# Five batches of bias loaded from another queue, and five steps moved in a decoder layer's hand-written order

## The chip, the cores and the metric

One core of one Trainium2 chip. The metric is the time in device microseconds. The kernel before takes 363.01 us, the median of 3 runs (362.93 to 364.16).

## The reference, cut to what matters

A decoder layer of three parts over x of shape (16 batches, 128 tokens, 128 features), each with a normalised input and a residual:

```python
x = x + self_attention(layernorm(x))                      # 16 heads of 8, causal, q = k = v = input
x = x + cross_attention(layernorm(x), ctx_1024, bias=fside_Bx16xSxS2_0, Wq.., Wk.., Wv.., Wo..)
x = x + ffn_layer(layernorm(x), ...)

def cross_attention(h, ctx, bias, ...):
    scores = einsum('bhtd,bhsd->bhts', q, k) + bias       # bias: (16, 16, 128, 128) f32, 1 MB a batch
    probs = softmax(scores); attn = einsum('bhts,bhsd->bhtd', probs, v)
    return attn.reshape(B, T, E) @ Wo.T + bo

def ffn_layer(x, ...):
    hn = layernorm(x) * ln1_g + ln1_b
    x = x + (softmax(q k / sqrt(8)) v) @ wo + bo          # attention over hn, 16 heads
    hn2 = layernorm(x) * ln2_g + ln2_b
    idx = argmax(hn2 @ gate_w + gate_b)                   # one of 8 experts for each token
    return x + expert[idx](hn2)                           # relu(hn2 @ w1 + b1) @ w2 + b2
```

## The kernel before

All of it is f32 and hand-scheduled: one instruction stream for each engine, written out in slots, with semaphores between the streams. There is one slot for each batch of each layer: b = 0 to 15 self attention, 16 to 31 cross attention, 32 to 47 the attention of the FFN layer; batches are prepared in pairs, q = b // 2. After the slots come the gates and the expert tiles. Each engine runs its own list of a slot strictly in order, so a step that waits holds up all that stands behind it on its engine.

How a pair q is normalised, four steps on four engines:

- DVE `norm_stats(q)` (L1195): mean and variance of the two batches into `meanvar`.
- POOL `inverse_deviation(q)` (L426): `vareps`, the power -1/2 into `rstd`, and `shift`.
- ACT `normalise(q)` (L1015): writes `xn`; it waits for `shift`.
- PE `transposes(q)` (L674). For a self pair ACT then copies it to `kT` (`take_selfT`, L1044), and POOL multiplies that by the lane mask into `q_lane` (`self_queries`, L463) and copies `xn` into `vaug` (`self_values`, L497). For a cross or FFN pair there follow `take_hT`, `qk_products`, `take_qk`, and on POOL `masked_keys` (`k_lane`, L469).

One slot b of self attention on PE: the scores of b (`self_scores`, "row products"), `add_outputs(b - 1)`, `out_transposed(b - 2)`, and in slots 1, 2, 3, 5, 7 and 9 the `transposes` of pairs 2, 3, 4, 5, 6 and 7; pair 8 (the first cross pair) in slot 10, pair 9 in slot 12, pair 10 in slot 14. On DVE: the causal mask of the second half of b (`mask_second_half`, L1282), then `attention(b - 2)` (L1301: `rowsum_inv`, `att`, and the residual into `x_sb`, L1315). On ACT: the first half of exp of b, the copy `take_out(b - 1)` (`outT`), the second half of exp, then in odd slots `take_selfT`, in even ones `normalise(q + 3)`. Slots 10, 12 and 14 have this `normalise` ahead of both exps (`early`, L1122). On POOL, in odd slots: `inverse_deviation(q + 4)`, `self_queries(q + 3)`, `self_values(q + 3)`; from slot 11 on `cross_residuals(q + 3)` (L505) in place of the last two.

Cross attention needs two slots of lead for the row maxima. PE computes the scores of b + 2 (`score_maxes`); DVE adds the bias (`row_maxes`, FIRST_STEP, L1264, which sets `s_mfree`) and takes the maxima (LAST_STEP, L1271), each for half of the heads; POOL subtracts the maxima (`subtract_maxes`, L479); PE transposes the result back into PSUM (`cross_scores`), ACT takes exp. The scores of all layers go through three pairs of PSUM banks in fixed turns (`pair_turns`, L73): the first half of the scores of b + 1 for the maxima takes the pair that the second half of those of b had, so `score_maxes(b + 1)` cannot start before the FIRST_STEP of (b, second half). In the two slots 14 and 15 (`BOTH_SUMS_FIRST`) DVE does the FIRST_STEP of both halves at the slot's start, and the second half's LAST_STEP later, for slot 14 even in slot 15.

`norm_stats(q + 4)` stands near the end of the odd slots, but for pairs 8, 9 and 10 in the even slots 8, 10 and 12 (`NORM_STATS_AT`). `ffn_residuals(q)` (L511) prepares `y_sb` from `x_sb`, `meanvar` and `rstd`: of pair 16 at the end of slot 27, of pair 17 at the end of slot 30 (`LATE_RESIDUALS`), of pair 18 in slot 31, and so on in odd slots.

Loads: SP issues x, the weights and then the bias of batches 0 to 4 (slots 16 to 20) into the five buffers `bias_in`, then eight of the sixteen 1 MB writes that clear the routed rows (`CLEAR_EARLY`), and between them `ctx_in`. The bias of the later slots is issued by ACT (`load_bias`, L1081), between the two exps of slots 16 to 26.

## Time and profile before

| | |
|---|---|
| time of the profiled execution | 363.01 us |
| span, first to last instruction | 361.3 us |
| busy: PE, POOL, DVE, ACT | 296.9, 252.4, 262.8, 200.9 us |
| share of the span: PE, POOL, DVE, ACT | 82, 70, 73, 56 % |
| share of the span in the chain that ended last: PE, POOL, DVE, ACT, issue | 32, 28, 12, 1, 11 % |
| mean granted TensorE clock | 0.974 of full speed |
| DMA traffic | 50.19 MB, mean 139 GB/s |

The span has 1.7 us around it that the records do not cover. Slots 0 to 15 run from about 7 to 76 us, slots 16 to 31 to about 190 us, the FFN slots to about 290 us, the expert tiles fill the rest. "Idle before" in a row is the time in which the engine had nothing to run just ahead of it, and what released it. ACTq and SPq are the issues of DMAs by ACT and SP. Engine times in rows overlap a little where an engine starts the next instruction before the last has drained.

### The profile page before, as it was taken

The numbers are of one execution on the slowest core, as the hardware profiler recorded it, in microseconds if no ns is written. First come the engines' busy times: TensorE is split into PE (matmuls) and PEld (weight loads), VectorE is DVE, ScalarE is ACT, GpSimd is POOL, SyncE is SP. The second block draws the span as 40 slices with busy tenths as digits, with TensorE's granted clock in tenths as the row PEclk, the third lists the DMA queues.
The fourth block names the chain that finished last, engine by engine and source line by source line (L and its number), as shares of the span: only waits on it lengthen the run. The fifth ranks groups of instructions, "written<-read, shape, count | busy, mean of one in ns | idle before, by whom it ended". The sixth has DMA issues, their size and how long they took to land.

```text
span 361.3 us, 10169 instructions
## 1 busy us (share of the span) xinstructions
PE 296.9 (82%) x3450; PEld 198.5 (55%) x3459; DVE 262.8 (73%) x673; ACT 200.9 (56%) x393; POOL 252.4 (70%) x359
## 2 busy tenths in 40 slices
PE   1888889768889999998978978888888964999993
PEld 0344445336556666666644544444444543899992
DVE  5568865798989989998655557576776588567782
ACT  3687787444555646555544735664554732565551
POOL 7896464269899988999997964857755564445544
PEclk9999999998999999999999999999999995799999
DMA  6599997012597887832112999735100111455100
GB/s 183 160 293 313 286 317 236 15 38 80 149 233 158 221 185 174 215 34 22 24 16 23 238 316 305 264 117 218 35 16 31 45 47 49 129 155 142 48 26 4
DMA packets 69186, 50.19 MB, mean 139 GB/s; under 512 B 36093, under 2 KB 50816, under 8 KB 69136
## 3 DMA queue, kind: packets, MB, share of 16 engines
q1 hardware_dynamic: 57600, 26.43, 30.2%
q10 hardware_dynamic: 10032, 19.96, 17.9%
q0 software_dynamic: 1504, 3.16, 2.6%
q8 instruction: 29, 0.48, 0.6%
q14 instruction: 21, 0.17, 0.2%
HBM read 28.48 MB, written 21.50 MB: 138 GB/s over the span
## 4 chain that ended last, share of the span: by engine, by line
PE 32%; POOL 28%; DVE 12%; issue 11%; DMA 1%; ACT 1%; SPq 0%; POOLq 0%; DVEq 0%; ACTq 0%
PE pair_banks L663 22%; POOL biased L483 15%; PE work_bank L663 5%; POOL k_lane L460 4%; DVE rowmax L1279 2%; POOL rstd L437 2%; DVE att L1310 2%; POOL x_sb L508 1%; DVE rowsum_inv L1304 1%; DVE pair_banks L1286 1%; PE work_bank L666 1%; POOL y_sb L516 1%; POOL shift L442 1%; PE small_bank L663 1%; PE small_bank L666 1%
## 5 line engine op out<-in xcount | busy, mean ns | idle before, releaser
L1064 ACT ACTIVATE probs<-pair_banks 128x1024 f32<-128x1024 f32 x96 | 97.9, 1024 | 52.6 <-PE pair_banks L666 36.1
L483 POOL TENSOR_TENSOR biased<-biased,rowmax 128x1024 f32<-128x1024 f32 x32 | 60.5, 1898 | 16.5 <-DVE rowmax L1271 16.3
L663 PE MATMUL work_bank<-probs,vaug 128*32 128x128 f32 x1472 | 50.6, 279 | 1.7 <-DVE vaug L1249 1.2
L663 PEld LDWEIGHTS work_bank<-probs,vaug 128*32 128x32 f32 x1472 | 38.0, 111 | 18.2 <-issue 13.6
L1279 DVE TENSOR_REDUCE rowmax<-pair_banks 128x8 f32<-128x1024 f32 x32 | 38.9, 1216 | 12.1 <-PE pair_banks L663 12.0
L1264 DVE TENSOR_TENSOR biased<-pair_banks,bias_in 128x1024 f32<-128x1024 f32 x32 | 38.7, 1214 | 8.3 <-PE pair_banks L663 4.9
L663 PE MATMUL pair_banks<-k_lane,qT 32*128 32x512 f32 x256 | 36.5, 639 | 4.1 <-DVE rowmax L1279 1.9
L663 PE MATMUL pair_banks<-q_lane,kT 32*128 32x512 f32 x256 | 37.3, 652 | 3.1 <-DVE biased L1264 1.7
L549 POOL DMA_INDIRECT out<-biased x23 | 22.6, 981 | 24.4 <-DVE biased L1444 23.1
L666 PE MATMUL pair_banks<-ident,biased 128*128 128x128 f32 x256 | 35.0, 280 | 5.6 <-DVE biased L1264 3.8
L666 PEld LDWEIGHTS pair_banks<-ident,biased 128*128 128x128 f32 x256 | 27.4, 141 | 21.5 <-issue 12.1
L1271 DVE TENSOR_REDUCE rowmax<-biased 128x8 f32<-128x1024 f32 x32 | 38.8, 1213 | 0.5
L1070 ACT COPY outT<-work_bank 128x256 f32<-128x256 f32 x46 | 17.1, 371 | 28.0 <-PE work_bank L663 27.6
L460 POOL TENSOR_TENSOR k_lane<-kT,in_lane 128x1024 f32<-128x1024 f32 x16 | 30.3, 1894 | 1.7 <-ACT kT L1054 1.7
L1286 DVE TENSOR_TENSOR pair_banks<-pair_banks,causal 128x1024 f32<-128x1024 f32 x16 | 19.7, 1228 | 15.5 <-PE pair_banks L663 15.5
L663 PE MATMUL pair_banks<-xn,probs 128*128 128x128 f32 x184 | 25.8, 288 | 0.0
L663 PE MATMUL pair_banks<-bias_in,probs 128*128 x184 | 24.8, 278 | 0.6 <-issue 0.4
L663 PEld LDWEIGHTS pair_banks<-xn,probs 128*128 128x128 f32 x184 | 24.0, 204 | 0.0
L1023 ACT ACTIVATE xn<-x_sb,shift,rstd 128x128 f32<-128x128 f32 x48 | 21.0, 487 | 5.4 <-POOL shift L442 5.4
L538 POOL DMA_INDIRECT routed_rows<-rows_out,position_i x16 | 16.3, 1021 | 10.5 <-DVE position_i L1357 7.6
L663 PEld LDWEIGHTS pair_banks<-bias_in,probs 128*128 128x128 f32 x184 | 22.4, 192 | 1.5 <-issue 1.4
L437 POOL TENSOR_TENSOR rstd<-vareps,minus_half 128x2 f32<-128x2 f32 (+1 forms) x24 | 19.8, 823 | 2.0
(204 smaller groups left out, 551.4 us busy)
## 6 DMA issues: line engine op xcount, KB each, us to landing
routed_rows<-cleared SPq DMA_DIRECT2D x8, 1028.0 KB, 14.5
routed_rows<-cleared ACTq DMA_DIRECT2D x8, 1028.0 KB, 6.7
bias_in<-in_w SPq DMA_DIRECT2D x16, 256.0 KB, 9.4
biased<-routed_rows SPq DMA_DIRECT2D x23, 128.5 KB, 2.2
ctx_in<-in_ctx SPq DMA_DIRECT2D x8, 128.0 KB, 6.0
att_scratch<-att SPq DMA_DIRECT2D x16, 64.0 KB, 4.6
att_rows<-att_scratch SPq DMA_DIRECT2D x16, 64.0 KB, 3.9
x_sb<-in_x SPq DMA_DIRECT2D x1, 640.0 KB, 4.8
```

The source lines that it names most:

```text
L437: nc.gpsimd.tensor_tensor(rstd[:, i, 0:kinds, :].rearrange("p k s -> p (k s)"), vareps[:, 0:kinds, :].rearrange("p k s -> p (k s)"), minus ...
L460: return nc.gpsimd.tensor_tensor(dst, src.unsqueeze(1).to_broadcast([128, G, PAIR]), in_lane[:].unsqueeze(2).to_broadcast([128, G, PAIR]), ...
L483: nc.gpsimd.tensor_tensor(v, v, rowmax[:, b % 2, 8 * half:8 * half + 8].unsqueeze(2).to_broadcast([128, 8, S]), ALU.subtract).then_inc(s_s ...
L549: nc.gpsimd.indirect_dma_start(out=out.rearrange("b s d -> (b s) d"), out_offset=bass.IndirectOffsetOnAxis(ap=tile_rows[:, i, 2 * D:WIDTH] ...
L663: return nc.tensor.matmul(o, lhsT, rhs, start=start, stop=stop, **kw)
L666: return nc.tensor.matmul(o, src, ident[:], start=True, stop=stop, is_transpose=True)
L1023: last = nc.scalar.activation(xn[:, i, s, :], x_sb[:, first + s, :], ACT.Identity, bias=shift[:, i, s:s + 1], scale=rstd[:, i, kind, s:s + 1])
L1064: nc.scalar.activation(probs[:, b % 2, 2 * half:2 * half + 2, :], pair("exp", b, half), ACT.Exp, scale=1.0 if layer(b) == CROSS else SCALE ...
L1264: nc.vector.tensor_tensor(biased[:, i, two, :], banks, bias_in[:, b % NBIAS, 8 * half:8 * half + 8, :].rearrange("p (g h) k -> p g (h k)", ...
L1271: nc.vector.tensor_reduce(peak, biased[:, i, two, :].rearrange("p g (h k) -> p (g h) k", k=S), AX.X, ALU.max).then_inc(s_rmax, 1)
L1279: nc.vector.tensor_reduce(peak, banks.rearrange("p g (h k) -> p (g h) k", k=S), AX.X, ALU.max).then_inc(s_mfree, 1)
L1286: nc.vector.tensor_tensor(banks, banks, causal[:].rearrange("p g k -> p (g k)").unsqueeze(1).to_broadcast([128, 2, G * S]), ALU.add).then_ ...
```

## The change

The bias of slots 16 to 20 is no longer issued by SP at the start: ACT issues it in slots 4, 6, 8, 10 and 12, between `take_out` and the second exp (`BIAS_AT`). `NORM_STATS_AT`, `BOTH_SUMS_FIRST` and `LATE_RESIDUALS` go. With that `norm_stats` of pairs 8, 9, 10 stands in slots 9, 11, 13; `normalise(8)` stands at the end of slot 10 and not at its start; the half of the maxima moved forward in slots 14 and 15 stands where every other slot has it; on POOL `inverse_deviation(q + 4)` now stands behind `self_queries`, `self_values`, `cross_residuals` or `ffn_residuals` of pair q + 3 in all odd slots (before, only in slots 17 to 25 and from 31 on); and `ffn_residuals` of pairs 16 and 17 stands ahead of the second `subtract_maxes` of slots 27 and 29.

```diff
--- before.py
+++ after.py
@@ -37,9 +37,7 @@
 
 PREPARED_AT = {1: 2, 2: 3, 3: 4, 5: 5, 7: 6, 9: 7}
 NORMED_AT = {0: 2, 1: 3}
-NORM_STATS_AT = {8: 8, 10: 9, 12: 10}
-BOTH_SUMS_FIRST = (FIRST_CROSS - 2, FIRST_CROSS - 1)
-LATE_RESIDUALS = {FIRST_FFN - 5: FFN_PAIR, FIRST_FFN - 2: FFN_PAIR + 1}
+BIAS_AT = {4: 16, 6: 17, 8: 18, 10: 19, 12: 20}
 SLOTS = NB - 2
 NORMS = {FIRST_FFN + 5 + 2 * g: g for g in range(5)}
 GATES = {b + 1: g for b, g in NORMS.items() if b + 1 < SLOTS}
@@ -390,9 +388,6 @@
             sp.dma_start(x_sb[:, 2:6, :], xr[:, 2:6, :]).then_inc(s_x[1], 16)
             sp.dma_start(x_sb[:, 6:B, :], xr[:, 6:B, :]).then_inc(s_x[2], 16)
             load_weights(0, len(weights))
-            for b in range(FIRST_CROSS, FIRST_CROSS + NBIAS):
-                sp.dma_start(bias_in[:, b % NBIAS, :, :],
-                             a["bias"][b - B].rearrange("h q k -> q h k")).then_inc(s_bias[b % NBIAS], 16)
 
             for b in range(NB + 1):
                 q = b // 2
@@ -616,24 +611,17 @@
                     masked_keys(q + 2)
                     if player(q + 2) == FFN:
                         masked_queries(q + 2)
-                norms_first = b < FIRST_CROSS or maxes and player(q + 3) == FFN
-                if b % 2 == 1 and q + 4 < NP and norms_first:
-                    inverse_deviation(q + 4)
-                if b % 2 == 1 and q + 3 < NP and player(q + 3) != FFN:
+                if b % 2 == 1 and q + 3 < NP:
                     if player(q + 3) == SELF:
                         self_queries(q + 3)
-                    (self_values, cross_residuals)[player(q + 3)](q + 3)
-                if b % 2 == 1 and q + 3 < NP and player(q + 3) == FFN and not maxes:
-                    ffn_residuals(q + 3)
-                if b % 2 == 1 and q + 4 < NP and not norms_first:
+                    (self_values, cross_residuals, ffn_residuals)[player(q + 3)](q + 3)
+                if b % 2 == 1 and q + 4 < NP:
                     inverse_deviation(q + 4)
                 if maxes:
                     subtract_maxes(b + 2, 1)
                 elif FIRST_FFN <= b + 2 < NB:
                     pool.wait_ge(s_dve_const, 4)
                     max_parts(b + 2)
-                if b in LATE_RESIDUALS:
-                    ffn_residuals(LATE_RESIDUALS[b])
                 if b == 2:
                     constants()
                 if b == 8:
@@ -1080,7 +1068,8 @@
 
             def load_bias(b):
                 i = b % NBIAS
-                act.wait_ge(s_mfree, 2 * (b - NBIAS - B) + 2)
+                if b - NBIAS >= FIRST_CROSS:
+                    act.wait_ge(s_mfree, 2 * (b - NBIAS - B) + 2)
                 nc.scalar.dma_start(bias_in[:, i, :, :],
                              a["bias"][b - B].rearrange("h q k -> q h k")).then_inc(s_bias[i], 16)
 
@@ -1119,7 +1108,7 @@
 
             for b in range(SLOTS):
                 q, c = b // 2, projected_first(b)
-                early = 10 <= b < FIRST_CROSS
+                early = 12 <= b < FIRST_CROSS
                 if early and b % 2 == 0:
                     normalise(q + 3)
                 if b < FIRST_FFN:
@@ -1129,7 +1118,9 @@
                 if b in CLEAR_LATE:
                     act.wait_ge(s_pool_const, 10)
                     clear_rows(nc.scalar, CLEAR_LATE[b])
-                if FIRST_CROSS <= b and b + NBIAS < FIRST_FFN:
+                if b in BIAS_AT:
+                    load_bias(BIAS_AT[b])
+                elif FIRST_CROSS <= b and b + NBIAS < FIRST_FFN:
                     load_bias(b + NBIAS)
                 if b < FIRST_FFN:
                     exponentials(b, 1)
@@ -1473,12 +1464,8 @@
                     last_stats(NORMS[b])
                 if maxes:
                     row_maxes(b + 2, 0, FIRST_STEP)
-                if b in BOTH_SUMS_FIRST:
-                    row_maxes(b + 2, 1, FIRST_STEP)
                 if b < FIRST_CROSS:
                     mask_second_half(b)
-                if b - 1 in BOTH_SUMS_FIRST and b in BOTH_SUMS_FIRST:
-                    row_maxes(b + 1, 1, LAST_STEP)
                 if 0 <= b - 2 < NB:
                     attention(b - 2)
                 if b == 4:
@@ -1513,13 +1500,10 @@
                     row_maxes(b + 2, 0, LAST_STEP)
                 if b % 2 == 0 and CROSS_PAIR <= q + 2 < NP and b < FIRST_FFN:
                     take_values(q + 2)
-                if b % 2 == 1 and q + 4 < NP and q + 4 not in NORM_STATS_AT.values():
+                if b % 2 == 1 and q + 4 < NP:
                     norm_stats(q + 4)
-                if b in NORM_STATS_AT:
-                    norm_stats(NORM_STATS_AT[b])
-                if maxes and b not in BOTH_SUMS_FIRST:
+                if maxes:
                     row_maxes(b + 2, 1, FIRST_STEP)
-                if maxes and not (b in BOTH_SUMS_FIRST and b + 1 in BOTH_SUMS_FIRST):
                     row_maxes(b + 2, 1, LAST_STEP)
                 if b % 2 == 0 and CROSS_PAIR <= q + 2 < NP and b >= FIRST_FFN:
                     take_values(q + 2)
```

## Rows read from the trace of the kernel before

**Rows 1.** Timeline, slots 1 to 3: start us, duration us, engine, instruction [idle before].

```profile
19.87 0.23 POOL L431 TENSOR_SCALAR vareps<-meanvar 128x2 f32<-128x2 f32 x1
...
20.14 0.42 ACT L1047 COPY kT<-small_bank 128x256 f32<-128x256 f32 x1
...
21.46 1.89 POOL L460 TENSOR_TENSOR q_lane<-kT,in_lane 128x1024 f32<-128x1024 f32 x1
...
21.54 0.88 ACT L1023 ACTIVATE xn<-x_sb,shift,rstd 128x128 f32<-128x128 f32 x2 [0.98 <-POOL shift L442]
...
23.23 0.35 ACT L1070 COPY outT<-work_bank 128x256 f32<-128x256 f32 x1
...
23.30 0.59 POOL L501 COPY vaug<-xn 128x128 f32<-128x128 f32 x2
...
24.40 0.37 ACT L1047 COPY kT<-small_bank 128x256 f32<-128x256 f32 x1
```

**Rows 2.** Timeline, slot 9 to 10: kT of pair 7 and its lane mask.

```profile
46.44 0.37 ACT L1047 COPY kT<-small_bank 128x256 f32<-128x256 f32 x1
...
46.89 1.89 POOL L460 TENSOR_TENSOR q_lane<-kT,in_lane 128x1024 f32<-128x1024 f32 x1 [0.80 <-ACT kT L1047]
```

**Rows 3.** Timeline, slots 10 to 14: pairs 8 and 9, exp of 14.

```profile
49.41 0.44 PE L666 MATMUL work_bank<-ident,xn 128*128 128x128 f32 x2
...
50.15 0.48 DVE L1210 BATCH_NORM_STATS2 stats<-x_sb 128x6 f32<-128x128 f32 x2
...
51.00 0.23 POOL L431 TENSOR_SCALAR vareps<-meanvar 128x2 f32<-128x2 f32 x1 [1.75 <-DVE meanvar L1214]
...
53.60 0.29 DVE L1315 TENSOR_TENSOR x_sb<-x_sb,att 128x128 f32<-128x128 f32 x1
...
58.19 0.25 PEld L666 LDWEIGHTS work_bank<-ident,xn 128*128 128x128 f32 x2
...
66.67 1.02 ACT L1064 ACTIVATE probs<-pair_banks 128x1024 f32<-128x1024 f32 x1 [1.99 <-PE pair_banks L663]
```

**Rows 4.** Timeline, slots 14 to 16: maxima, bias sums, subtraction.

```profile
69.77 1.14 PE L663 MATMUL pair_banks<-k_lane,qT 32*128 32x512 f32 x8
...
70.00 0.48 DVE L1249 TENSOR_TENSOR vaug<-small_bank,rows 128x128 f32<-128x128 f32 x2
...
71.01 2.36 DVE L1264 TENSOR_TENSOR biased<-pair_banks,bias_in 128x1024 f32<-128x1024 f32 x2 [0.53 <-PE pair_banks L663]
...
76.02 1.90 POOL L483 TENSOR_TENSOR biased<-biased,rowmax 128x1024 f32<-128x1024 f32 x1 [2.11 <-DVE rowmax L1271]
...
76.47 1.59 DVE L1315 TENSOR_TENSOR x_sb<-x_sb,att 128x128 f32<-128x128 f32 x1
...
82.16 1.09 PE L666 MATMUL pair_banks<-ident,biased 128*128 128x128 f32 x8 [3.79 <-DVE biased L1264]
...
85.63 1.90 POOL L483 TENSOR_TENSOR biased<-biased,rowmax 128x1024 f32<-128x1024 f32 x1
```

**Rows 5.** Timeline, slot 16: add_outputs(15) after the wait.

```profile
83.98 1.94 PE L663 MATMUL work_bank<-probs,vaug 128*32 128x128 f32 x32
```

**Rows 6.** Windows: busy us of each engine, granted clock, DMA share, GB/s.

```profile
84.00:85.00 1.00, 1.00 (x21) 0.93 (x24) 0.97 (x4) 1.00 (x3) 1.00 (x1) 0.50 0.00 0
```

**Rows 7.** Timeline, slots 27 to 32: residuals, normalise(18), max_transposed(33).

```profile
162.28 1.59 POOL L516 TENSOR_SCALAR y_sb<-x_sb,meanvar,rstd 128x128 f32<-128x128 f32 x2
...
163.96 0.88 POOL L522 TENSOR_TENSOR y_sb<-y_sb,rows 128x128 f32<-128x128 f32 x2
...
176.44 0.88 ACT L1023 ACTIVATE xn<-x_sb,shift,rstd 128x128 f32<-128x128 f32 x2 [0.16 <-POOL shift L442]
...
190.34 0.21 PE L789 MATMUL small_bank<-identb,maxparts 128*128 128x128 bf16 x1 [1.77 <-POOL maxparts L494]
```

**Rows 8.** Issues of a bias load by ACT: ns min/median/max.

```profile
L1084 ACTq DMA_DIRECT2D bias_in<-in_bias x11: 693/694/897, 78.3 to 147.9; - x11
```

**Rows 9.** The same by SP.

```profile
L394 SPq DMA_DIRECT2D bias_in<-in_bias x5: 870/3213/4152, 9.9 to 23.2; - x5
```

## The prediction, made before the changed kernel ran

> **What bounds the kernel now.** I read the page first: PE is busy for 82% of the span, POOL 70, DVE 73, ACT 56, and the chain that ended last is made of PE (32%), POOL (28%) and DVE (12%). No engine bounds all of it, so I read the timeline of slots 1 to 3, where the new order first acts, then slots 9 to 18 and 27 to 32, then the issues of the bias loads. The reader should see three things. In self attention the streams are tied by hand-overs, and ACT already waits 0.98 us for `shift` of pair 4 [rows 1]. In slots 14 to 16 DVE and POOL wait for each other [rows 4]. At the entrance of the FFN layer POOL is what PE waits for, 1.77 us [rows 7].
>
> **Change 1: on POOL the lane mask and the copy go ahead of the inverse deviation (slots 1 to 15).** No work is added, the order alone costs. Before: `vareps` at 19.87, ACT starts `normalise(4)` 1.67 us later, at 21.54 [rows 1]. Only then comes the mask `q_lane` at 21.46, followed by the copy, which ends at 23.30 + 0.59 = 23.89: 2.43 us for the two. In the new order the mask of pair 3 waits for its `kT`, ready at 20.14 + 0.42 = 20.56. With a hand-over of 0.08 us (kT ends at 46.44 + 0.37 = 46.81, mask at 46.89 [rows 2]): 20.56 + 0.08 + 2.43 + 1.67 = 24.74 for `normalise(4)`, 3.20 us late.
>
> ACT is in order, and behind `normalise(4)` stand both exps of slot 3, `outT` and `kT` of pair 4. These run without a gap in the rows: from 21.54 to 24.40 + 0.37 = 24.77, 3.23 us [rows 1]. So a ring closes: normalise(q), exps, kT(q), mask(q), copy(q), inverse(q + 1), normalise(q + 1), of 3.23 + 0.08 + 2.43 + 1.67 = 7.41 us for two slots. PE, DVE and the other slot's exps fit beside it. The ring turns four times: `normalise(8)` at 24.74 + 4 x 7.41 = 54.38. `transposes(8)` stands in slot 10 on PE, and pair 8 is normalised only at the end of that slot: 54.38 + 0.88 + 0.05 = 55.31, against 49.41 [rows 3]: **+5.9 us**. This contains what the old order lost in the same stretch. The four early loads of change 4 fall into it too.
>
> **Change 2: `norm_stats` of pairs 9 and 10 one slot later.** Pair 9: the residual of batch 9 starts 53.60 - 49.41 = 4.19 us after `transposes(8)` and takes 0.29; the statistics now follow it; POOL starts 51.00 - 50.15 = 0.85 us after they do [rows 3], ACT 1.67 us later. 55.31 + 4.19 + 0.29 + 0.85 + 1.67 = 62.31 for `normalise(9)`, which stands ahead of the exps of slot 12. `outT` follows 23.23 - 21.54 = 1.69 us later and takes 0.35 [rows 1], then PE transposes pair 9: 64.4 against 58.19 [rows 3], **+6.2 us in all**, only 0.3 more, as PE had to do the rest of slots 11 and 12 anyway. Pair 10: the same delay falls into the 1.99 us that ACT is idle ahead of exp of slot 14 [rows 3]; I cost it at nothing, and at up to 1 us if that cover is short.
>
> **Change 3: the maxima of slots 14 and 15 in the ordinary order.** I leave the 6.2 us out here. The bias sum takes 2.36 / 2 = 1.2 us [rows 4]. The second half's sum of slot 16 now comes after `vaug`, at 70.00 + 0.48 = 70.5, and ends at 71.7. `score_maxes(17)` needs its banks: 71.7 against 69.77, 1.9 us late. The maxima of that half (1.2 us) leave slot 15's way to `x_sb`, so batch 13's residual is at 77.4 against 76.47, and it is no longer held: before it took 1.59 us and ended at 78.06, just after POOL's subtraction (76.02 + 1.90 = 77.92), where an undisturbed one takes 0.29 [rows 3, 4]. So that detour is nearly paid back by 79. Then the second half of slot 17 (sum and maxima) is done at 81.9, the sum of slot 18 at 83.1, `cross_scores(16)`'s second half at 83.2 against 82.16, and batch 14's residual, at 83.8, meets POOL's next subtraction (83.2 to 85.1) and is held to 85.3; the maxima, 1.2 us, end at 86.5, and POOL subtracts at 86.6 against 85.63 [rows 4]: **+1.0 us**. Bounds: 0, if the hold goes the other way, and 4, if the banks' waits add up instead of hiding in each other. I take 1.0, the value of the rows.
>
> The Trainium skill (SBUF — State Buffer, on its two physically separate sides) says that a DVE instruction with two SBUF inputs and a GpSimd one that reads SBUF exclude each other for their whole duration. The 1.59 us row beside the subtraction agrees. By that rule the residuals of slots 4, 6 and 8, which meet the old mask, go free with the new order; the ring hides them, so the sum is the same by it.
>
> **Change 4: five bias loads on ACT.** ACT issues a load in 0.69 us (0.90 at most) [rows 8], 0.35 of it beside `outT`. In slots 4 to 10 ACT has 4.2 us from `kT(q)` to `normalise(q + 1)` (0.08 + 2.43 + 1.67) and about 2.0 us of work, plus about 0.9 of waits for PE: some 1.3 us are free and cover it. In slot 12 the second exp ends about as PE needs it. Cost 0. The other end is SP's issue, 3.21 us in the middle and 4.15 at most [rows 9], while the loads before it were still under way; see the rivals. What it frees (SP and the transfers of the first 27 us) nobody waits for in the timeline of slots 0 to 3: gain 0.
>
> The skill (DMA: Bandwidth & Descriptors, "Issuing engines are not separate DMA queues") says that loads from SP and ACT interleave on the same engines, so the bias will share with the clearing writes; a later landing costs nothing, as each load has five slots or more.
>
> **Change 5: `ffn_residuals` of pairs 16 and 17 earlier, the inverse behind them.** POOL's total is the same. Slot 27: `shift(17)` comes 2.5 us later (1.59 + 0.88 [rows 7]), about when ACT gets to it: 0. Slot 29: `normalise(18)` at 176.44 already waits 0.16 us for POOL, so it slips by 2.5, and with it PE, which stands behind it. But at 190.34 PE waits 1.77 us for POOL anyway [rows 7]: 2.5 - 1.8 = 0.7 at most; DVE in turn no longer waits for `y_sb` of pair 17. Between 0 and 0.7 (2.5 without the cover) I take **+0.5 us**.
>
> **Sum.** 6.2 + 1.0 + 0.5 = 7.7 us. The profiled execution took 363.01 us, 1.7 over its span, and is the median itself: 363.0 + 7.7 = **370.7 us**. The FFN slots and the expert tiles are not touched.
>
> **Rivals.**
> - *PE's clock falls.* In the new order PE is idle from about 51.4 to 55.3, 3.9 us. Before, after an idle stretch of 3.79 us [rows 4], the granted clock stood at 0.50 at 84 us, 1.2 of 2.4 GHz [rows 6], and `add_outputs(15)` took 1.94 us [rows 5], twice as long. There it lay beside POOL's work; in slot 11 the same would lie on the path: two or three pieces at about 1 us more, +2: 372.7.
> - *ACT's issue is held by full queues.* The clearing writes run at the same time. At SP's 3.21 us [rows 9], less 0.35 and the 1.3 free, each of slots 4, 6, 8, 10 adds 1.6: +6, 377. Against it: ACT has only one load in the queue and 7.4 us between two.
> - *The ring does not close, and the held residuals win: faster.* Place: DVE in slots 4 to 17. The old order costs 1.59 - 0.29 = 1.3 us at batch 13's residual and about 0.8 us for the statistics of pair 8 ahead of a mask that PE waits for. If `normalise` had 2.43 us of slack, only the gain would be left: 363.0 - 2.1 = 360.9. It decides at a slack of 2.4 us; the 0.98 us that ACT already waits [rows 1] speaks against it.
> - *The ring closes once.* If kT were early enough in later pairs, only the first 3.2 us would stay, less the 2.1 gained: 364.1.
> - *Slots 14 to 17 at the upper end (4 us):* 373.7.
>
> **How the numbers follow.** Forecast 0.62, alone 368.5 to 372.5; the clock 0.15; the held issue 0.08; slots 14 to 17 0.07; the ring once 0.04; faster 0.04. From 366.5 to 375 leaves out about the last two and the held issue. What can be told from no change is 0.5%, 1.8 us: 361.2 to 364.8. Faster 0.03, same 0.04 (the ring once, and a part of the faster case), slower 0.93.
>
> **What would show it.** In the timeline after: `q_lane` of pair 3 ahead of `vareps` of pair 4; ACT idle ahead of `xn` by about 3 us in slot 2, and again in slots 4, 6, 8 and 10; `normalise` of pairs 4 to 8 7.4 us apart; `transposes(8)` near 55.3 after an idle PE; the same stretch offset by about 6 us in slots 12 to 14, 7 in slot 18, 7.7 at the FFN layer's start and to the end. ACTq issues near 0.7 us show change 4 right, issues over 1.5 us wrong. If `normalise(4)` starts before 23 us, the main step is wrong; if the offset in slot 14 is below 4 us, the ring is.

## The result, and the profile after

The kernel after took 378.98 us (median of 4 runs, 377.07 to 379.77) beside 363.59 us for the kernel before (4 runs, 362.93 to 366.86): a ratio of 1.0366, 95% interval 1.0322 to 1.0409. The prediction was 370.7 us, range 366.5 to 375.0. The sign was right; of the 13 us by that ratio, 7.7 were forecast. A later repeat (e13 below) gave 377.41 beside 365.81, ratio 1.0325 [1.0292, 1.0358].

The page of the profile after, a row of part 2: the granted clock in 40 slices of 9.4 us.

```profile
PEclk9998998986999999999969999999999996599997
```

Before, this row reads 9999999998999999999999999999999995799999. The fourth, seventh, ninth and twenty-first digits fell and the tenth is deeper. The pair near the end was there already; the last digit fell from 9 to 7, inside the expert tiles.

I measure delay by the start of one exp in both traces. Before, the first exp of slot 14 starts at 66.67 us [rows 3], that of slot 18 at 96.55 and that of slot 33 at 198.73. After, the timeline of ACT has them here:

```profile
75.73 1.02 ACT L1052 ACTIVATE probs<-pair_banks 128x1024 f32<-128x1024 f32 x1 [0.64 <-PE pair_banks L651]
...
108.75 1.03 ACT L1052 ACTIVATE probs<-pair_banks 128x1024 f32<-128x1024 f32 x1 [2.28 <-PE pair_banks L654]
...
213.59 1.02 ACT L1052 ACTIVATE probs<-pair_banks 128x1024 f32<-128x1024 f32 x1
```

So the delays are 9.06, 12.20 and 14.86 us, where the prediction had 6.2, 7.2 and 7.7. From there to the end little is added: the whole span is 15.2 us longer (376.5 against 361.3). Three terms were too small: slots 3 to 14 (9.1 against 6.2), slots 14 to 18 (3.1 against 1.0), the FFN entrance (2.7 against 0.5).

The timeline after, slots 2 to 10, answers to [rows 1 to 3]:

```profile
20.82 1.89 POOL L455 TENSOR_TENSOR q_lane<-kT,in_lane 128x1024 f32<-128x1024 f32 x1 [0.85 <-ACT kT L1035]
...
23.27 0.23 POOL L426 TENSOR_SCALAR vareps<-meanvar 128x2 f32<-128x2 f32 x1
...
25.07 0.88 ACT L1011 ACTIVATE xn<-x_sb,shift,rstd 128x128 f32<-128x128 f32 x2 [4.33 <-POOL shift L437]
...
26.09 0.41 PE L654 MATMUL small_bank<-ident,xn 128*128 128x128 f32 x2 [3.18 <-ACT xn L1011]
...
32.52 0.88 ACT L1011 ACTIVATE xn<-x_sb,shift,rstd 128x128 f32<-128x128 f32 x2
...
40.48 0.87 ACT L1011 ACTIVATE xn<-x_sb,shift,rstd 128x128 f32<-128x128 f32 x2
...
48.20 0.88 ACT L1011 ACTIVATE xn<-x_sb,shift,rstd 128x128 f32<-128x128 f32 x2 [0.48 <-POOL shift L437]
...
55.73 0.88 ACT L1011 ACTIVATE xn<-x_sb,shift,rstd 128x128 f32<-128x128 f32 x2 [0.87 <-POOL shift L437]
...
56.75 0.41 PE L654 MATMUL work_bank<-ident,xn 128*128 128x128 f32 x2 [3.49 <-ACT xn L1011]
...
57.74 1.73 PE L651 MATMUL pair_banks<-q_lane,kT 32*128 32x512 f32 x8
...
59.40 1.94 PE L651 MATMUL work_bank<-probs,vaug 128*32 128x128 f32 x32
```

These lines show the ring: the mask of pair 3 is ahead of `vareps` of pair 4, ACT waits for `shift` (4.33 us in the first turn; ahead of 32.52 and 40.48 it does not wait at all), and `normalise` of pairs 4 to 8 starts at 25.07, 32.52, 40.48, 48.20 and 55.73, so 7.45, 7.96, 7.72 and 7.53 us apart (forecast 7.41). By then PE has stood idle for 3.49 us, and the pieces behind that are slow: `add_outputs` takes 1.94 us where an undisturbed one takes 1.08.

The windows after (us, busy of PE, PEld, DVE, ACT, POOL, granted clock, DMA share, GB/s), beside [rows 6]:

```profile
28.00:30.00 2.00, 2.00 (x36) 1.38 (x32) 1.23 (x1) 1.32 (x3) 1.62 (x1) 0.50 1.04 369
58.00:60.00 2.00, 2.00 (x20) 0.62 (x20) 0.39 (x1) 0.52 (x2) 0.00 (x0) 0.54 1.03 303
84.00:86.00 2.00, 2.00 (x24) 0.68 (x20) 0.49 (x1) 0.62 (x1) 0.83 (x1) 0.50 0.03 8
86.00:88.00 2.00, 2.00 (x27) 1.29 (x20) 0.87 (x2) 1.12 (x3) 0.00 (x0) 0.50 0.00 0
92.00:94.00 2.00, 2.00 (x12) 0.78 (x9) 1.52 (x2) 0.00 (x0) 1.73 (x5) 0.57 0.00 0
193.00:196.00 3.00, 3.00 (x14) 1.27 (x13) 0.74 (x2) 0.56 (x1) 3.00 (x3) 0.50 0.00 0
```

A clock of 0.50 is 1.2 of 2.4 GHz. In all these windows PE is busy the whole time, and neither DVE nor ACT is; that suggests, but does not show, that the low clock is on the path. The timeline shows what was ahead of each. The first followed PE's 3.18 us of idle up to 26.09 and the second its 3.49 us, both above. For the others PE was idle for 1.83 us up to 80.73, 2.35 up to 91.75 and 2.59 up to 192.39:

```profile
80.73 1.14 PE L651 MATMUL pair_banks<-k_lane,qT 32*128 32x512 f32 x8 [1.83 <-DVE biased L1255]
...
85.27 1.94 PE L651 MATMUL work_bank<-probs,vaug 128*32 128x128 f32 x32
...
91.75 1.60 PE L651 MATMUL pair_banks<-k_lane,qT 32*128 32x512 f32 x8 [2.35 <-DVE biased L1255]
93.27 1.97 PE L654 MATMUL pair_banks<-ident,biased 128*128 128x128 f32 x8
...
191.20 0.88 ACT L1011 ACTIVATE xn<-x_sb,shift,rstd 128x128 f32<-128x128 f32 x2 [2.71 <-POOL shift L437]
192.39 0.69 PE L654 MATMUL work_bank<-ident,xn 128*128 128x128 f32 x2 [2.59 <-ACT outT L1058]
...
193.43 2.09 PE L651 MATMUL pair_banks<-k_lane,qT 32*128 32x512 f32 x8
```

My theory from here: the order costs about what the prediction worked out, and each new wait of PE is paid a second time, as the pieces behind it run at half clock. The rival: the order alone costs it all, and the low clock changes nothing.

The Trainium skill (TensorE: Matmul & The Clock Gate, "HAM oscillation — how this bites in real kernels") tells of a kernel that starts cold after every single wait of its loop and so pays the clock's fall again and again. These rows agree, with waits for other engines in place of its waits for DMA: five such stretches of half clock between 20 and 200 us, one before.

### The profile page after: what moved, and what is told of

Read it like the earlier page. It is cut to its first block, busy times and chain, and to the rows that moved or that the text cites. A ratio compares the mean times of both kernels' runs of the same rounds, so it can differ in the third digit from the quotient of the medians.

```text
span 376.5 us, 10169 instructions
## 1 busy us (share of the span) xinstructions
PE 307.1 (82%) x3450; PEld 204.1 (54%) x3459; DVE 260.5 (69%) x673; ACT 200.4 (53%) x398; POOL 252.8 (67%) x359
## 4 chain that ended last, share of the span: by engine, by line
PE 44%; DVE 17%; issue 12%; POOL 7%; ACT 4%; DMA 1%; ACTq 0%; SPq 0%; DVEq 0%; POOLq 0%
PE pair_banks L651 25%; PE work_bank L651 8%; DVE biased L1255 5%; PE pair_banks L654 4%; DVE rowmax L1270 3%; POOL biased L478 2%; PE work_bank L654 2%; DVE att L1301 2%; ACT xn L1011 2%; PE small_bank L654 1%; DVE rowsum_inv L1295 1%; DVE rowmax L1262 1%; PE small_bank L651 1%; ACT outT L1058 1%; PE small_bank L777 1%
## 5 line engine op out<-in xcount | busy, mean ns | idle before, releaser
L651 PE MATMUL work_bank<-probs,vaug 128*32 128x128 f32 x1472 | 52.3, 285 | 2.8 <-issue 1.5
L651 PEld LDWEIGHTS work_bank<-probs,vaug 128*32 128x32 f32 x1472 | 39.2, 113 | 21.5 <-issue 17.3
L651 PE MATMUL pair_banks<-k_lane,qT 32*128 32x512 f32 x256 | 37.9, 662 | 7.5 <-DVE biased L1255 5.1
L651 PE MATMUL pair_banks<-q_lane,kT 32*128 32x512 f32 x256 | 39.7, 693 | 2.4 <-DVE biased L1255 1.5
L654 PEld LDWEIGHTS pair_banks<-ident,biased 128*128 128x128 f32 x256 | 29.5, 148 | 18.4 <-issue 13.3
L654 PE MATMUL pair_banks<-ident,biased 128*128 128x128 f32 x256 | 37.0, 290 | 1.8
L455 POOL TENSOR_TENSOR q_lane<-kT,in_lane 128x1024 f32<-128x1024 f32 x8 | 15.1, 1892 | 15.5 <-ACT kT L1035 12.1
```

Of the source, the lines that this page charges most:

```text
L455: return nc.gpsimd.tensor_tensor(dst, src.unsqueeze(1).to_broadcast([128, G, PAIR]), in_lane[:].unsqueeze(2).to_broadcast([128, G, PAIR]), ...
L651: return nc.tensor.matmul(o, lhsT, rhs, start=start, stop=stop, **kw)
L654: return nc.tensor.matmul(o, src, ident[:], start=True, stop=stop, is_transpose=True)
```

## The experiments

### Each part alone

All four start from the kernel before. Change 1 alone (e1), only the order on POOL in slots 1 to 15:

```diff
-norms_first = b < FIRST_CROSS or maxes and player(q + 3) == FFN
+norms_first = maxes and player(q + 3) == FFN
```

> The kernel before with one part of the change: in slots 1 to 15 POOL does the lane mask and the copy of pair q + 3 ahead of the inverse deviation of pair q + 4. Theory A (order alone, PE at full clock all along): the ring of 7.4 us closes, normalise of pairs 4 to 7 comes at 24.7, 32.1, 39.6 and 47.0 us, and as pair 8 is here normalised ahead of the exps of slot 10, the kernel is 7 us slower. Theory B (order, and PE's clock falls after the longer idle stretches that the ring makes): the same ring, but at least one fall of the granted clock before 60 us, and 9 to 11 us slower. Theory C (most of the loss is elsewhere): under 4 us slower.

Measured: 376.04 us (373.01 to 376.53), ratio 1.0305 [1.025, 1.036]. This part makes most of the loss: slot 14 is 11.2 us late, more than in the kernel after. With only this part changed, `normalise(8)` still stands ahead of `outT` of slot 10, and `transposes(8)`, which needs both, starts at 58.19 after 4.34 us of idle; in the kernel after at 56.75.

Change 3 alone (e2):

```diff
-BOTH_SUMS_FIRST = (FIRST_CROSS - 2, FIRST_CROSS - 1)
+BOTH_SUMS_FIRST = ()
```

> The kernel before with one part of the change: the second half's bias sum of slots 14 and 15 in its ordinary place. Theory A: +1.0 us, at most 1.5, and no more falls of the clock between 70 and 90 us than before (one). Theory B: PE's idle stretches ahead of the score products of slots 15 and 16 bring a second fall of the clock onto the path, +2.5 to 3.5 us.

Measured: 367.36 us (365.89 to 370.5), 1.0071 [1.0031, 1.011], so 2.2 us by the medians, between the two theories. In the profiled execution, the slowest of the seven (370.5 us), the delay grows by 3.3 us from slot 14 to slot 18, and the clock is at 0.50 twice between 70 and 90 us, from 74 to 81 and from 84 to 88, as Theory B has it.

Change 5 alone (e3):

```diff
-LATE_RESIDUALS = {FIRST_FFN - 5: FFN_PAIR, FIRST_FFN - 2: FFN_PAIR + 1}
+LATE_RESIDUALS = {}
-norms_first = b < FIRST_CROSS or maxes and player(q + 3) == FFN
+norms_first = b < FIRST_CROSS
-if b % 2 == 1 and q + 3 < NP and player(q + 3) == FFN and not maxes:
+if b % 2 == 1 and q + 3 < NP and player(q + 3) == FFN:
     ffn_residuals(q + 3)
```

> The kernel before with one part of the change: ffn_residuals of pairs 16 and 17 in slots 27 and 29, ahead of the inverse deviation and of the second subtraction. Theory A: +0.5 us, as PE waits for POOL 12 us later anyway. Theory B: PE idles 2.6 us ahead of the transposes of pair 18, the clock falls there, and the kernel is 2.5 to 3 us slower.

Measured: 366.69 us (365.25 to 367.78), 1.0069 [1.0029, 1.0109]; nothing until slot 30, 2.5 us more from there to slot 33 and no more after it, behind an idle stretch of 2.62 us. That is Theory B by the place and the fall of the clock; by the medians the loss is 1.5 us, less than its 2.5 to 3.

Change 4 alone (e4), the `BIAS_AT` part of the diff:

```diff
+BIAS_AT = {4: 16, 6: 17, 8: 18, 10: 19, 12: 20}
...
+if b in BIAS_AT:
+    load_bias(BIAS_AT[b])
```

> The kernel before with one part of the change: the bias of slots 16 to 20 issued by ACT in slots 4 to 12 instead of by SP at the start. Theory A: each issue of 0.7 us is covered, within 0.5 us of before. Theory B (the issue keeps ACT's next instruction back by 0.7 to 1.4 us, and without the ring there is no slack to hide it): 1 to 3 us slower, with the second exp of slots 4, 6 and 8 started later behind each issue. Theory C (freeing the first 27 us of transfers helps): faster by 0.5 us or more.

Measured: 365.46 us (363.78 to 367.68), 1.0014 [0.9982, 1.0047]: no difference that the runs can tell, though the interval leaves room for 1.7 us. In the kernel after, the issues take (ns min/median/max):

```profile
L1073 ACTq DMA_DIRECT2D bias_in<-in_bias x16: 702/704/1282, 30.5 to 160.1; - x16
```

The median is near that of [rows 8], and even the longest is far from the 3.21 us in the middle of [rows 9]. That one, 1.28 us in slot 6 of the kernel after, kept the exp behind it back by 1.41 us. The time fits Theory A. The trace of e4 fits Theory B's mechanism in part: the second exp of slot 4 starts 0.71 us later behind its issue, and slot 9 is 1.1 us late before any fall of the clock (1.38 less the 0.25 that are there from slot 0). Outside the ring a cost of up to some 1 us is thus neither shown nor excluded by the times.

Change 2 alone (e5):

```diff
-NORM_STATS_AT = {8: 8, 10: 9, 12: 10}
+NORM_STATS_AT = {}
-early = 10 <= b < FIRST_CROSS
+early = 12 <= b < FIRST_CROSS
```

> The kernel before with change 2 alone: the statistics of pairs 9 and 10 behind the residual of their slot, and those of pair 8 back at the ordinary place. Theory A (the order alone is paid, as in the prediction's step 2): at most +0.3 us to slot 14, nothing in slots 0 to 8, so 365.2 to 365.8 us beside a kernel before at 365.2. Theory B (every delay of normalise(9) leaves PE idle ahead of transposes(9) and its clock falls there): the offset of the exps jumps by 1 to 2 us more in slots 12 and 13, and the time is 366.5 to 367.5. Theory C: pair 8's statistics leave the way of a mask that PE waits for, 0.5 to 1 us faster.

Measured: 367.28 us (365.89 to 368.46), 1.0066 [1.0035, 1.0097], slot 14 3.25 us late. Theory B, but at another place than I had put it: PE waits 1.98 us for `normalise(8)`, ahead of `transposes(8)`, not of pair 9's.

The kernel after without change 1 (e7):

```diff
+if b % 2 == 1 and b < FIRST_CROSS:
+    inverse_deviation(q + 4)
 if b % 2 == 1 and q + 3 < NP:
     ...
-if b % 2 == 1 and q + 4 < NP:
+if b % 2 == 1 and q + 4 < NP and b >= FIRST_CROSS:
     inverse_deviation(q + 4)
```

> The kernel after with change 1 undone alone: the inverse deviation is ahead of the mask and the copy again in slots 1 to 15, all else is new. Theory A (the parts add up: from the single parts +2.2 for the sums, +1.5 for the residuals, +0.3 for the bias loads, 0 to 0.5 for the statistics): 369.2 to 369.7 us beside a kernel before at 365.2, and the ring of normalise(4) to (8) is gone, normalise(4) starts at 21.5. Theory B (the other parts cost only because the ring has eaten the slack): 365 to 367. Theory C (without the ring the late statistics become the wait of slots 11 to 13): over 371.

Measured: 370.12 us (369.09 to 372.79), 1.0158 [1.0095, 1.0221]; `normalise(4)` is back at 21.81. The time is nearest to Theory A, but the parts don't add up freely: by their ratios, 1 to 5 alone give 3.05 + 0.66 + 0.71 + 0.14 + 0.69 = 5.25%, and together 3.25 to 3.66%. Changes 1 and 2 both make `transposes(8)` late, and a common delay is paid once; what the overlap is worth was not measured by itself.

### The same orders with PE's idle stretches filled

The filler is a matmul whose result nobody reads, written into a bank that is free or that the next real matmul overwrites, in front of that matmul's wait:

```diff
+def fill(bk, count):
+    for _ in range(count):
+        mm(bk[:], identb[:], causal[:].rearrange("p g k -> p (g k)"))
 def transposes(q):
     ...
+    fill(bk, {4: 10, 8: 12}.get(q, 0))
     pe.wait_ge(s_xn, q + 1)
```

and likewise 8 ahead of `score_maxes(17)` and of `score_maxes(18)`, where the claim of the second bank pair now goes first, so that the fillers have a bank, and 10 ahead of `transposes(18)`. A claim is PE's wait until a bank has been let go. The kernel after with all of these (e6):

> The kernel after, with matmuls of 128x512 whose result nobody reads put on PE in the stretches where it stood idle: 10 ahead of transposes(4), 12 ahead of transposes(8), 8 ahead of score_maxes(17) and of score_maxes(18), 10 ahead of transposes(18). At 0.21 us each they take 1.7 to 2.6 us of idle stretches of 1.8 to 3.5 us, so they add little to the path. Theory A (the new order alone costs the 14 us, the low clock is a bystander): no change, 377 to 379 us. Theory B (order plus falls of PE's clock: about half of what the prediction missed is pieces that ran at half clock after these idle stretches): the rows of granted clock 0.50 in 20 to 200 us are gone, the exps of slot 14 are about 7 us late instead of 9.1, those of slot 18 about 8.5 instead of 12.2, and the time is 371 to 374 us.

Measured: 372.12 us (371.01 to 373.01), ratio to before 1.02 [1.0155, 1.0244], against 1.0325 [1.0292, 1.0358] for the same order unfilled (e13), each beside the kernel before on its own chip. The intervals don't meet: some 5 us go away by giving PE more work. That is Theory B. The windows of this kernel at the same times:

```profile
58.00:60.00 2.00, 1.88 (x39) 1.17 (x36) 1.47 (x2) 1.60 (x3) 0.00 (x0) 1.00 1.03 378
...
84.00:86.00 2.00, 2.00 (x10) 1.14 (x10) 1.97 (x5) 1.57 (x3) 0.19 (x1) 1.00 0.00 0
86.00:88.00 2.00, 1.06 (x7) 0.41 (x9) 1.93 (x5) 0.00 (x0) 2.00 (x2) 1.00 0.00 0
92.00:94.00 2.00, 1.30 (x28) 0.80 (x20) 2.00 (x5) 1.27 (x4) 0.65 (x2) 1.00 0.99 323
```

The clock is at 1.00 in all of them, and in every microsecond from 20 to 200 us. (A fall at 224 us, where nothing is filled, costs this execution 0.9 us behind slot 33.) And the ring stands in its timeline as the prediction drew it:

```profile
25.11 0.88 ACT L1020 ACTIVATE xn<-x_sb,shift,rstd 128x128 f32<-128x128 f32 x2 [4.32 <-POOL shift L437]
...
32.61 0.88 ACT L1020 ACTIVATE xn<-x_sb,shift,rstd 128x128 f32<-128x128 f32 x2 [1.21 <-POOL shift L437]
...
55.25 0.88 ACT L1020 ACTIVATE xn<-x_sb,shift,rstd 128x128 f32<-128x128 f32 x2 [1.50 <-POOL shift L437]
...
56.19 0.44 PE L654 MATMUL work_bank<-ident,xn 128*128 128x128 f32 x2 [1.14 <-ACT xn L1020]
```

Turns of 7.50 us, all released by `shift`. The repeat of the kernel after, on the chip of the three below (e13, no edit):

> The kernel after, unchanged, on the chip of the three runs below it, as their common measure. By its earlier runs: 377 to 379 us beside a kernel before at 365.1, so 12 to 13 us; if chips or executions differ enough to move the verdict, under 375.

Measured: 377.41 us (376.44 to 379.37), clock falls at the same five places.

Then each part alone, filled. Change 1: the first version (e11) had 14 fillers inside `transposes(8)`, behind its claim of the work bank, 10 ahead of `transposes(4)` and 14 ahead of the second half of `cross_scores(16)`.

> Change 1 alone (the new POOL order of slots 1 to 15), with unread matmuls in the idle stretches it showed: 10 ahead of transposes(4), 14 ahead of transposes(8), 14 ahead of the second half of cross_scores(16). Theory B (of its 11 us about 7 are the ring and 4 are pieces at half clock): slot 14 about 7 us late instead of 11.1, time 370 to 372 beside 376.0 without them. Theory A (the 11 us are the ring alone, so the prediction's 5.9 was a mis-sized ring): slot 14 still 10 to 11 us late and 374.5 or more.

Measured: 375.87 us (373.88 to 376.4), 1.0291 [1.025, 1.0333]. It looks like Theory A and tells nothing of it, as the timeline shows:

```profile
57.76 4.32 PE L663 MATMUL work_bank<-causal,identb 128*128 128x512 bf16 x13 [3.61 <-ACT outT L1078]
61.92 0.38 PE L666 MATMUL work_bank<-ident,xn 128*128 128x128 f32 x2
```

The claim waits for `outT`, so the fillers ran after the idle stretch, at half clock, and themselves put the transposes off to 61.92, 3.7 us later than in e1. So fillers by themselves gain nothing (375.87 us against 376.04 in e1); they have to run in the wait. With the 14 in front of the claim, in a bank that is free then, and the others as before (e14):

```diff
+if q == 8:
+    claim(PAIR_BANKS["exp", 11, 0])
+    fill(bank_of("exp", 11, 0), 14)
 claim(prep_name(q))
```

> Change 1 alone with unread matmuls again, but the 14 of slot 10 in front of the claim of the work bank (in the earlier try they stood behind it and delayed transposes(8) themselves). Theory B (ring 7 to 8 us, the rest clock): slot 14 is 7.5 to 8.5 us late instead of 11.1, the half-clock stretches at 56 and 94 us are gone, 371 to 372.5 us beside 376.0 without them. Theory A (the 11 us are order alone, because normalise(8) stands ahead of outT in this kernel and transposes(8) waits for both): slot 14 at 10.5 or more, 374 or more.

Measured: 370.45 us (368.93 to 370.88), 1.0118 [1.0085, 1.0152]; slot 14 is 8.0 us late instead of 11.2. The fillers at `cross_scores(16)` also take away the fall that the kernel before has at 83 us: slot 18 is 6.0 us late, 2.0 less than slot 14. So of the 5.6 us between e1 and e14 some 2 were never a cost of change 1. Change 2 with 7 fillers ahead of `transposes(8)` (e12):

> Change 2 alone (statistics of pairs 8 to 10 in the new places, normalise(8) at the end of slot 10), with 7 unread matmuls in the 1.98 us that PE waited ahead of transposes(8). Theory B (transposes(8) is 1.5 us late by the order, the rest of the 3.2 us is a fall of the clock): slot 14 about 1.5 us late, 365.5 to 366.5 us. Theory A (order alone): slot 14 still 3.2 us late, 367.3 us.

Measured: 365.46 us (364.93 to 366.66), 1.0005 [0.9979, 1.003]; slot 14 late by 1.4 us, not 3.2. Change 3 with 8 ahead of `score_maxes(17)` and (18) each (e15):

> Change 3 alone with 8 unread matmuls ahead of score_maxes(17) and 8 ahead of score_maxes(18), where PE was idle 1.83 and 2.81 us. Theory B (the order costs the 1.0 us of the prediction or less, the fall after the idle stretch the other 2.3): slot 18 at most 1 us late against 3.3 in the version without them, the half clock at 74 to 81 and 84 to 88 us is gone, 364.5 to 366 us. Theory A (the order costs the 3.3): slot 18 still 3 us late, 367 to 368.

Measured: 366.42 us (365.03 to 368.38), 1.0017 [0.9994, 1.0041]; slots 14 to 18 add 1.2 us, not 3.3. Both figures are a little above what Theory B allowed (366 us and 1 us), and a fall of the clock is left at 89 to 92 us. Change 5 with 10 ahead of `transposes(18)` (e16):

> Change 5 alone with 10 unread matmuls ahead of transposes(18), where PE was idle 2.62 us and its clock fell. Theory B (order 0 to 0.5 as predicted, fall 2.3): from slot 33 on at most 0.5 us late instead of 2.6, 365 to 365.7 us. Theory A (PE's cover at 190 us is not there and the order costs the 2.5): slot 33 still 2.5 us late, 366.7 to 367.7.

Measured: 366.12 us (365.11 to 366.93), 1.0024 [0.9999, 1.0049]; 0.35 us at slot 33, not 2.5; the time is 0.4 us above Theory B's. For change 2 the intervals with and without fillers don't meet; for 3 and 5 they overlap, and there the traces, one each, carry the reading. For change 5 they show it most plainly. The timeline of change 5 alone:

```profile
180.30 0.69 PE L666 MATMUL work_bank<-ident,xn 128*128 128x128 f32 x2 [2.62 <-ACT outT L1070]
180.78 0.63 PE L663 MATMUL small_bank<-w_xo,attT 128*128 128x128 f32 x2
181.35 2.09 PE L663 MATMUL pair_banks<-k_lane,qT 32*128 32x512 f32 x8
183.37 1.97 PE L666 MATMUL pair_banks<-ident,biased 128*128 128x128 f32 x8
```

and of the same with fillers:

```profile
177.84 2.11 PE L663 MATMUL pair_banks<-causal,identb 128*128 128x512 bf16 x9
180.39 0.44 PE L666 MATMUL work_bank<-ident,xn 128*128 128x128 f32 x2 [0.44 <-ACT outT L1077]
180.67 0.44 PE L663 MATMUL small_bank<-w_xo,attT 128*128 128x128 f32 x2
181.03 1.14 PE L663 MATMUL pair_banks<-k_lane,qT 32*128 32x512 f32 x8
182.11 1.09 PE L666 MATMUL pair_banks<-ident,biased 128*128 128x128 f32 x8
```

With the fillers the transposes start 0.09 us later, yet three pieces on, the scores are in PSUM about 2.1 us earlier (183.37 + 1.97 = 185.3 against 182.11 + 1.09 = 183.2).

### The kernel before, filled

16 ahead of the second half of `cross_scores(16)` (where it stood idle for 3.79 us [rows 4]), 7 ahead of `max_transposed(33)` and 24 in the tail (e8); then also 5 and 7 ahead of `transposes(5)` and (7) (e10); and the same FFN and tail fillers added to the filled kernel after (e9).

```diff
 out_transposed(b - 2)
+if b == 16:
+    claim("work")
+    fill(work, 16)
 cross_scores(b, 1)
```

> The kernel before, with matmuls of 128x512 whose result nobody reads in PE's idle stretches: 16 ahead of the second half of cross_scores(16), 7 ahead of max_transposed(33), and 8, 3, 7 and 6 in the tail between rank(5) and rank(6). Theory B (idle stretches of PE cost a second time through the clock): the low granted clock at 83 to 87 us and at 298 to 312 us is gone and the kernel is 2 to 3 us faster than before, 362 to 363.5 beside 365.2. Theory A (what runs at half clock is not on the path, or the extra matmuls take as much as they give): the same within 0.5%.

> The filled kernel before, with 5 more unread matmuls ahead of transposes(5) and 7 ahead of transposes(7), where PE was idle 1.40 and 1.88 us and the granted clock fell in some executions. Theory B: the fall at 47 us is gone in every execution, the time is 360.3 to 361.5 us and the spread between runs is smaller than the 2.9 us of the version without them. Theory A (the extra matmuls delay the transposes as much as the clock gives back): 362 or more.

> The kernel after with the unread matmuls of the earlier filled version (ahead of transposes(4), (8), (18) and of score_maxes(17), (18)) and those that the filled kernel before has at the FFN layer's start and in the tail. Beside the filled kernel before it compares the two orders with PE's idle stretches filled in both. Theory B (the order costs what its waits cost, about 8 us, and the rest of the 13 us was the clock): 369.5 to 370.5 us, which is the filled kernel before at 362.2 plus 8. Theory A (the filled version of after was faster for another reason, and the orders still differ by 13 us when both are filled): over 373 us, or no gain over 372.1.

Measured: e8 362.18 us (360.33 to 363.19), 0.9905 [0.9874, 0.9935]; e10 361.34 us (360.41 to 362.41), 0.9896 [0.9865, 0.9928], spread 2.0 us against 2.9; e9 373.33 us (372.04 to 374.15), 1.0209 [1.0176, 1.0243]. e8 is 3 us faster than the kernel before, as Theory B has it; the half clock at 83 to 87 us is gone, that at 298 to 312 us is not gone but down to 4 us. e10 is 3.7 us faster than the kernel before beside it (365.08); by their intervals e8 and e10 can't be told apart. The window in which e8 was at 0.50 reads so in e10:

```profile
48.00:50.00 2.00, 1.88 (x39) 1.43 (x39) 1.78 (x3) 1.94 (x3) 1.35 (x3) 1.00 1.08 319
```

e9 missed what Theory B expected (369.5 to 370.5), is no faster than e6, and so came out as Theory A was worded: the two orders, both filled, differ by 12.0 us (373.33 less 361.34; 1.0209 against 0.9896), as much as unfilled (377.41 less 365.81 is 11.6). That the order costs 8 us and the clock the rest is therefore true only beside the kernel before as it stands. The traces give three parts of it. One filler did harm: the 7 ahead of `max_transposed(33)` ran until 199.83, and slot 33 is 9.5 us late against 8.19 in e6. Its tail is longer too: the span grew by 11.1 us (372.4 less 361.3), the slots by 9.4. Beside the filled kernel before something else comes in: the old fall at 83 to 87 us, which I had taken to lie beside POOL's work, costs 1.8 us (slot 18 of e10 is 1.76 us early). The new order has no such stretch there, so it gets these 1.8 us back when it is compared with the kernel before, and not when it is compared with e10.

Delay in us of the first exp of a slot against the kernel before, from one profiled execution each:

| kernel | slot 14 | slot 18 | slot 33 |
|---|---|---|---|
| after | 9.06 | 12.20 | 14.86 |
| after, filled (e6) | 6.94 | 7.87 | 8.19 |
| predicted | 6.2 | 7.2 | 7.7 |
| after, filled in the tail too (e9) | 7.19 | 8.12 | 9.47 |
| change 1 (e1) / filled (e14) | 11.16 / 8.00 | 11.05 / 6.04 | 12.12 / 7.03 |
| change 2 (e5) / filled (e12) | 3.25 / 1.38 | 3.26 / 1.38 | 4.41 / 2.62 |
| change 3 (e2) / filled (e15) | 1.82 / 0.29 | 5.14 / 1.48 | 6.11 / 1.45 |
| change 5 (e3) / filled (e16) | 0.07 / 0.17 | 0.09 / 0.18 | 2.61 / 0.53 |
| change 4 (e4) | 2.50 | 2.50 | 3.58 |
| after without change 1 (e7) | 4.34 | 6.46 | 6.78 |
| before, filled (e10) | 0.10 | -1.76 | -1.74 |

Up to 0.3 us of each figure is already there in slot 0. Some 1 to 1.5 us in single rows (slot 14 of e2 and e4, slot 33 of e1, e2, e4, e5, e12 and e14) come from falls at places that the edit doesn't touch; the medians of many runs even that out.

## Why the prediction failed, step by step

- **The mechanism of change 1** was right: order on POOL, ACT's wait for `shift`, a ring of four turns from `normalise(4)` to `normalise(8)`. Filled, a turn takes 7.50 to 7.60 us (forecast 7.41), `normalise(8)` is at 55.25 (54.38), `transposes(8)` at 56.19 (55.31). After, unfilled, it is 56.75, and `add_outputs` and the row products behind it run slow.
- **Change 2's +0.3** is right with the ring and at full clock: `transposes(8)` is 56.19 - 49.41 = 6.8 late in e6 and slot 14 6.94. Alone and unfilled it costs 3.25, which the prediction didn't need, since the ring covers most of it.
- **Change 3's +1.0** is the order's price: 0.93 in e6 (7.87 - 6.94), 1.2 in e15. Unfilled it is 3.1, the first mis-sized step here: the waits for banks were seen, the clock behind them was not.
- **Change 4 at 0** stands within what the runs can tell, and the held issue (6 us) did not come. The traces have up to some 1 us outside the ring: slot 14 is 4.34 us late in e7 and 3.25 in e5, which lacks the loads (and change 3, which acts later).
- **Change 5's +0.5** is 0.3 in e6 and 0.35 in e16; unfilled 2.7 and 2.5. The cover that the prediction named, PE's wait for `maxparts`, was there; the loss was in the pieces ahead of it, at half clock.
- **The rival "PE's clock falls"** is the step that failed. It was priced as one event in slot 11, +2 us, chance 0.15, although by the prediction's own delays PE had to wait in slots 3, 11, 15, 16 and 30, and the sum has no term for it. It came in each of them. By the table: 9.06 - 6.94 = 2.1 up to slot 14, (12.20 - 9.06) - 0.93 = 2.2 to slot 18, (14.86 - 12.20) - 0.32 = 2.3 to slot 33, together 6.7 of the 7.2 us missed. These are five stretches, so 1.3 us each: slot 3's is mostly taken up again before slot 10 (`normalise(8)` at 55.73 against 55.25), the one behind `transposes(8)` costs 1.6 (the residual of batch 9 follows it by 62.49 - 56.75 = 5.7 us, not by 4.19 as in [rows 3]), the one at the FFN entrance 2.3. In the repeat (e13) the same three differences are 2.2, 3.2 and 1.3, together 6.6: the total holds, the share of a single place does not. So +2 was about right for one stretch, and their number and the chance were wrong.
- **The base.** The sum started at 363.0. Beside the runs of its own comparison (363.59) that is 0.6 us low; in later comparisons, on three chips, the kernel before has medians of 365.1 to 365.8 (17 to 23 runs each), so the profiled execution, at a granted clock of 0.974, was from its low end, and the absolute forecast would be about 2 us low there. The slower runs are those with the lower granted clock (last section), which points to falls that come in some executions and not in others.
- **The sentence that the old fall at 84 us "lay beside POOL's work"** was wrong: e10 gains 1.8 us there. The filled new order is free of that fall, so its 8.2 us beside the kernel before as it stands understate the order by 1.8.

Which way the comparison is made matters. Against the kernel before as it stands, the order costs 8.2 us at slot 33 (e6) and the clock another 6.7. With both orders filled the new one is 8.19 + 1.74 = 9.9 us later there, and by the medians 10.8 us slower (e6 and e10) or 12.0 (e9 and e10), where the unfilled ones differ by 11.6 (377.41 - 365.81). The forecast of 7.7 us is near the 8.2 alone. What stays open is why the tail of e9 is some 1.7 us longer than that of the kernel before. Change 1's share of the order's price, with `normalise(8)` at its new place, was not run by itself either.

## To carry to other kernels

Where a change makes TensorE wait at a new place, write two terms: the wait, and the next pieces at half clock, from rows of the kernel's own slow stretches (here 1.3 us a place on average, up to 2.3); count every place, not one. Look how far the granted clock of the profiled execution is from that of the other runs before you add to its time. A few unread matmuls in front of the wait, in a bank that is already free, take the second term away; behind a claim that is granted late they are a delay of their own.

## What the hardware showed beyond that

- Short waits were enough. The half clock was seen behind idle stretches of 1.83, 2.35, 2.59, 3.18 and 3.49 us in the kernel after, with some of 0.6 to 0.7 us close to the shortest (ahead of 77.75 and 83.26), and not behind every one as long: in the profiled execution of before PE was idle for 1.88 us ahead of 45.96 and stayed at full clock, in that of e8 for the same 1.88 us ahead of 46.19 and fell. The Trainium skill (TensorE: Matmul & The Clock Gate, "A second HAM failure mode: psum-queue depth-cycling") says that brief idle times between groups of matmuls, where they come often enough, swing the clock back and forth. These rows agree in that stretches of under 3 us sufficed.
- One program has several times. The runs of before beside e5 to e8 are at 362.8 to 363.2 us for five of the six with a mean clock of 0.974 or 0.975, and at 365.3 to 367.2 for the eight at 0.957 to 0.962.
- Extra work can save time: e10 has 59 matmuls more than before and takes 1.04% less [0.7, 1.35].
